# A graph-attention kernel: block numbers packed in one word for VectorE, statistics and weights inside the edge preparation, accumulator cleared by ScalarE

## The diff under test

VectorE's block numbers are no longer loaded from memory one by one: before the attention they are packed, 16 of a chunk in one integer (the first number, one bit for each step to the next unit, and the parity of the chunk), and VectorE loads that word once for each chunk and takes it apart with register operations. The statistics of the first 25 tiles of x, their scales and the columns that depend on the weights move from the head of the projection into the edge preparation; x is loaded in three parts instead of two. The accumulator is cleared by ScalarE with two copies of a zero column instead of a fill on VectorE. `rel` and `cut` are stored a second time or in another layout, one row for each of the 32 tiles of a chunk, and the loads of them that the attention did first are issued in the projection, with the load of the block numbers. `cut` loses a padding column.

```diff
+X_PARTS = ((0, 12), (12, LN_HALF), (LN_HALF, NT - 1))
 def prepare_edges(nc, k):   # SyncE
                 sp.dma_start(k.rel_rows.rearrange("(g p e) -> p g e", p=P, e=P), rel_bf[:, :, :]).then_inc(stored, 16)
+                for a in range(P // T):
+                    sp.dma_start(k.rel_chunks.rearrange("t (g a) e -> a t g e", a=P // T)[a],
+                                 rel_bf[a * T:(a + 1) * T]).then_inc(stored, 16)
                 sp.wait_ge(rel_ready, 4)
-                sp.dma_start(k.cut_rows.rearrange("(g p e) -> p g e", p=P, e=P), cut_bf[:, :, :]).then_inc(stored, 16)
+                for a in range(P // T):
+                    sp.dma_start(k.cut_chunks.rearrange("t (g a) e -> a t g e", a=P // T)[a],
+                                 cut_bf[a * T:(a + 1) * T]).then_inc(stored, 16)
...
             def _(act):
+                load_x(0)
                 act.dma_start(k.att_all[:, :], ...)
...
+                load_x(1)
+                load_x(2)
...
+                act.wait_ge(patterned, 1)
+                for a, b in ((0, NT // 2), (NT // 2, NT)):
+                    nc.scalar.copy(k.acc[:, a:b, :], k.iota_row[:, 0:1][:, :, None].to_broadcast([P, b - a, XW]))
+                    if a == 0:
+                        give_root(nc, k, act, k.ln_tmp[:, 1, 0:LN_HALF], k.ln_tmp[:, 0, 0:LN_HALF])
...
             def _(dve):
-                nc.vector.memset(k.acc[:, :, :], 0.0)
+                dve.wait_ge(k.x_in[0], 16)
+                for t in range(*X_PARTS[0]):
+                    measure(nc, k, t)
+                dve.wait_ge(k.w_in, 16 * (1 + 2 * DH))
+                # the loop over a, h and the att_ext columns, moved here from project_nodes
+                dve.wait_ge(k.x_in[1], 16)
+                for t in range(*X_PARTS[1]):
+                    measure(nc, k, t)
 
                 dve.wait_ge(picked[0], 16 * SG)
...
                 nc.vector.tensor_scalar(cut_bf[:, :, 1:P], cut_bf[:, :, 1:P], -NEG, None, ALU.mult).then_inc(rel_ready, 1)
+                scales(nc, k, dve, link, 0, LN_HALF)
                 dve.wait_ge(picked[1], 16 * SG)
 
+def measure(nc, k, t):
+    nc.vector.bn_stats(k.ln_stats[:, bass.ds(t, 1), :], k.x_all[:, bass.ds(t, 1), :]).then_inc(k.stat_done, 1)
+
+def scales(nc, k, dve, link, a, b):
+    dve.wait_ge(k.stat_done, b)
+    norm_scale(nc, link, k.ln_stats[:, a:b], k.ln_mean[:, a:b], k.ln_rstd[:, a:b], k.ln_tmp[:, :, a:b],
+               lambda var: ask_root(nc, k, dve, var))
 
 def project_nodes(nc, k):   # SyncE
+                sp.dma_start(k.blocks[:, :], k.block_rows[:, 0:NCH * NU]).then_inc(k.fixed, 16)
+                for h in range(H):
+                    for out, rows in ((k.rel_r, k.rel_chunks), (k.cut, k.cut_chunks)):
+                        sp.dma_start(out[h * T:(h + 1) * T], rows[:, 0:NCH, :]).then_inc(k.fixed, 16)
                 tiles(sp, NTP, RING, RING, store)
+                sp.wait_ge(k.fixed, 16 * (1 + 2 * H))
 
+ADD = 27
+WORD_BASE = 64
+WORD_HALF = WORD_BASE * 2 ** (NU - 1)
+
+def pack_blocks(nc, k, link, rows, bits, bit):
+    flat = rows[:, :, :].rearrange("o c h -> o (c h)")
+    nc.vector.memset(rows[:, 0:2, :], 0.0)
+    link(nc.vector.memset(rows[:, NCH:, :], float(NT - 1)))
+    nc.vector.tensor_copy(flat[:, ADD:ADD + NCH * NU], k.blocks[:, :])
+    link(nc.vector.memset(bit[:, 0:1], float(WORD_BASE // 2)))
+    for h in range(1, NU):
+        link(nc.vector.tensor_scalar(bit[:, h:h + 1], bit[:, h - 1:h], 2.0, None, ALU.mult))
+    link(nc.vector.tensor_tensor(bits[:, :, 1:NU], rows[:, :, 1:NU], rows[:, :, 0:NU - 1], ALU.subtract))
+    link(nc.vector.tensor_tensor(bits[:, :, 1:NU], bits[:, :, 1:NU], bit[:, None, 1:NU].to_broadcast([1, NCH + 2, NU - 1]),
+                                 ALU.mult))
+    link(nc.vector.tensor_copy(bits[:, :, 0], rows[:, :, 0]))
+    link(nc.vector.tensor_reduce(rows[:, :, 0], bits[:, :, :], AX.X, ALU.add))
+    nc.vector.scalar_tensor_tensor(k.words[:, :], k.parity[:, 0:NCH + 2], float(WORD_HALF), rows[:, :, 0],
+                                   ALU.mult, ALU.add)
+
+def blocks_of(word):
+    block, blocks = (word & (WORD_BASE - 1)).with_bounds(min_val=0, max_val=NT - 1), []
+    for h in range(NU):
+        if h:
+            block = (block + ((word >> (5 + h)) & 1)).with_bounds(min_val=0, max_val=NT - 1)
+        blocks.append(block)
+    return blocks
 
 def attend(nc, k):   # SyncE
-                    sp.dma_start(k.blocks[:, :], k.block_rows[:, 0:NCH * NU]).then_inc(blocks_in, 16)
-                    for h in range(H):
-                        sp.dma_start(rel_r[h * T:(h + 1) * T], k.rel_rows[0:SLOTS * P].rearrange(...)).then_inc(fixed, 16)
-                        sp.dma_start(cut[h * T:(h + 1) * T, :, 0:P], k.cut_rows[0:SLOTS * P].rearrange(...)).then_inc(fixed, 16)
...
             def _(dve):
-                dve.wait_ge(fixed, 32 * H)
+                pack_blocks(nc, k, link_on(dve, k), rows, bits, bit)
...
                 def step(c):
+                    word = nc.values_load_multi_w_load_instructions(k.words[:, bass.ds(c, 1)], engines=[mybir.EngineType.DVE],
+                                                                    min_val=0, max_val=2 * WORD_HALF - 1)[1][0]
+                    blocks = blocks_of(word)
...
-                                  for s in ring_half(mybir.EngineType.DVE, c)]
+                                  for s in (odd, (odd + 1) & 1)]
                     for h in range(NU):
                         sums = behind(c, h, ADD)
-                        if sums:
-                            block = load_blocks(nc, k, mybir.EngineType.DVE, sums[0] * NU + sums[2], 1)[0]
...
-                            add_up(sums[0], sums[2], block, not has_logits(c))
+                            add_up(sums[0], sums[2], blocks[h], not has_logits(c))
```

More of the change, by code:

```diff
@@ L177, in prepare_edges @@
         blank = sb("p_blank", [1, 2])
+        w_att = sb("w_att", [P, 2, 2, D])
         padded, loaded, iotas = sem("p_padded"), sem("p_loaded"), sem("p_iotas")
@@ L217, in _ @@
                 sp.dma_start(k.rel_rows.rearrange("(g p e) -> p g e", p=P, e=P), rel_bf[:, :, :]).then_inc(stored, 16)
+                for a in range(P // T):
+                    sp.dma_start(k.rel_chunks.rearrange("t (g a) e -> a t g e", a=P // T)[a],
+                                 rel_bf[a * T:(a + 1) * T]).then_inc(stored, 16)
                 sp.wait_ge(rel_ready, 4)
-                sp.dma_start(k.cut_rows.rearrange("(g p e) -> p g e", p=P, e=P), cut_bf[:, :, :]).then_inc(stored, 16)
+                for a in range(P // T):
+                    sp.dma_start(k.cut_chunks.rearrange("t (g a) e -> a t g e", a=P // T)[a],
+                                 cut_bf[a * T:(a + 1) * T]).then_inc(stored, 16)
                 sp.wait_ge(gates_ready, 1)
                 sp.dma_start(k.gate_rows, gates[:, :]).then_inc(stored, 16)
-                sp.wait_ge(stored, 64)
+                sp.wait_ge(stored, 16 * (3 + 2 * (P // T)))
             @block.scalar
@@ L227, in _, with load_x @@
                 act.wait_ge(loaded, ALL_ROWS)
+                def load_x(i):
+                    a, b = X_PARTS[i]
+                    act.dma_start(k.x_all[:, a:b, :], k.x[a * P:b * P, :].rearrange("(t p) d -> p t d", p=P)).then_inc(k.x_in[i], 16)
+                load_x(0)
                 act.dma_start(k.att_all[:, :], k.att.rearrange("h c -> (h c)").partition_broadcast(P)).then_inc(k.w_in, 16)
@@ L232, in _ @@
                                       w[h * P:(h + 1) * P].rearrange("p (n c) -> p n c", c=C)).then_inc(k.w_in, 16)
-                for i, (a, b) in enumerate(((0, LN_HALF), (LN_HALF, NT - 1))):
-                    act.dma_start(k.x_all[:, a:b, :], k.x[a * P:b * P, :].rearrange("(t p) d -> p t d", p=P)).then_inc(k.x_in[i], 16)
+                load_x(1)
+                load_x(2)
                 act.wait_ge(padded, 3)
-                act.dma_start(k.x_all[0:NTAIL, NT - 1, :], k.x[(NT - 1) * P:N, :]).then_inc(k.x_in[1], 16)
+                act.dma_start(k.x_all[0:NTAIL, NT - 1, :], k.x[(NT - 1) * P:N, :]).then_inc(k.x_in[2], 16)
+                act.wait_ge(patterned, 1)
[3 more added lines that the diff above has]
+                        give_root(nc, k, act, k.ln_tmp[:, 1, 0:LN_HALF], k.ln_tmp[:, 0, 0:LN_HALF])
             @block.gpsimd
@@ L292, in _ @@
                 link(nc.vector.tensor_scalar(blk_at[:, :], blk[:, :], float(P), None, ALU.mult))
-                nc.vector.memset(k.acc[:, :, :], 0.0)
+                dve.wait_ge(k.x_in[0], 16)
+                for t in range(*X_PARTS[0]):
+                    measure(nc, k, t)
+                dve.wait_ge(k.w_in, 16 * (1 + 2 * DH))
+                for a in range(2):
+                    for h in range(DH):
+                        half = heads_of(k.w_ext[:, a, h, :])
+                        link(nc.vector.scalar_tensor_tensor(w_att[:, a, h, :].rearrange("p (h c) -> p h c", c=C),
+                                                            half[:, :, 0:C], SLOPE,
```

(74 more changed lines are left out.)

## What the kernel has to compute

```python
def _L0_gnn_ref(x, edge_index, W_l, W_r, att, ...):        # n = 6250 nodes, D = 256, H = 4 heads, C = 64
    loop = jnp.arange(n); src, dst = edge_index with loop appended to both   # 106250 edges
    xl = (x @ W_l).reshape(n, H, C)
    xr = (x @ W_r).reshape(n, H, C)
    feat = xl[src] + xr[dst]
    feat = jnp.where(feat >= 0, feat, 0.2 * feat)
    logits = jnp.einsum('ehc,hc->eh', feat, att)
    seg_max = jax.ops.segment_max(logits, dst, num_segments=n)
    ex = jnp.exp(logits - seg_max[dst])
    alpha = ex / (jax.ops.segment_sum(ex, dst, num_segments=n)[dst] + 1e-16)
    out = jax.ops.segment_sum(alpha[:, :, None] * xl[src], dst, num_segments=n)
    h = _batchnorm(out.reshape(n, H * C) + bias + x, gamma1, beta1)
    return _batchnorm(jax.nn.relu(h @ W1 + b1) @ W2 + b2 + h, gamma2, beta2)

x = x + _L0_gnn_ref(_layernorm(x), edge_index, ...)         # src and dst are sorted by dst beforehand
x = x + _L0_ffn_ref(_layernorm(x), ...)                     # 8 experts, the 2 best of each token
```

## Baseline

| | before |
|---|---|
| time, median of 3 | 2511.21 us |
| profiled execution: its time, its span | 2509.61 us, 2507.3 us |
| busy: PE, PEld, DVE, ACT, POOL | 2118.3, 1762.4, 1603.9, 1222.9, 1287.1 us |

### Its profile

One profiled execution on the slowest core, in us unless ns is written; L12 is line 12 of the kernel. 1 busy time (PEld: TensorE's weight loads), 2 busy tenths in 40 slices (PEclk: granted clock), 3 DMA queues, 4 the chain that ended last, 5 costly groups with the idle time before them and its releaser, 6 DMA issues. The chain is left out here.

```text
span 2507.3 us, 47876 instructions
## 1 busy us (share of the span) xinstructions
PE 2118.3 (84%) x9585; PEld 1762.4 (70%) x9586; DVE 1603.9 (64%) x3444; ACT 1222.9 (49%) x3090; POOL 1287.1 (51%) x1265
## 2 busy tenths in 40 slices
PE   1877999999999999999999999549666399999960
PEld 0765787887887787787787787338566288888850
DVE  6655888888888888888888888874654201111104
ACT  0333666666666666666666666335423132222210
POOL 2236776666666666666666663650047612222220
PEclk9998999999999999999999999659655599999985
DMA  5468655555555555555555653440323444444429
GB/s 167 155 184 197 183 164 156 163 164 155 162 164 155 163 164 153 167 164 151 168 163 150 168 162 88 136 152 0 90 74 87 122 152 139 138 141 136 148 69 284
DMA packets 281859, 369.68 MB, mean 147 GB/s; under 512 B 58848, under 2 KB 225148, under 8 KB 281812
## 3 DMA queue, kind: packets, MB, share of 16 engines
q1 hardware_dynamic: 196299, 196.82, 26.6%
q0 software_dynamic: 63232, 152.33, 22.4%
q10 hardware_dynamic: 22280, 20.01, 2.5%
HBM read 312.82 MB, written 57.95 MB: 148 GB/s over the span
## 5 line engine op out<-in xcount | busy, mean ns | idle before, releaser
L720 POOL DMA_INDIRECT ring<-xl_rows,a_idx x928 | 927.7, 1000 | 433.0 <-issue 304.2
L1032 PE MATMUL a_f_ps<-a_xr_w,a_hot_n 128*128 128x268 f32 x1856 | 578.5, 393 | 33.5 <-ACT a_hot_n L786 28.6
L1034 PE MATMUL a_f_ps<-ring,ident 128*128 128x264 f32 x1856 | 565.7, 387 | 0.0
L1045 PE MATMUL a_o_ps<-ring,a_hot_e 128*128 128x264 f32 x1856 | 494.3, 390 | 21.9 <-DVE acc L932 17.7
L902 DVE SCALAR_TENSOR_TENSOR a_pos<-a_f_ps,att_ext 128x528 f32<-128x528 f32 x464 | 326.7, 704 | 184.5 <-PE a_f_ps L1034 154.6
L1032 PEld LDWEIGHTS a_f_ps<-a_xr_w,a_hot_n 128*128 128x128 f32 x1856 | 346.0, 190 | 95.6 <-issue 40.4
L1045 PEld LDWEIGHTS a_o_ps<-ring,a_hot_e 128*128 128x128 f32 x1856 | 344.0, 190 | 91.2 <-issue 30.5
L1034 PEld LDWEIGHTS a_f_ps<-ring,ident 128*128 128x128 f32 x1856 | 353.3, 190 | 66.8
L912 DVE TENSOR_REDUCE a_lg<-a_pos 128x8 f32<-128x528 f32 x464 | 322.9, 696 | 0.8
L920 DVE TENSOR_TENSOR ring<-ring (+1 forms) x464 | 316.1, 681 | 0.0
L796 ACT ACTIVATE a_far_e<-iota_row,a_near_rel 128x128 f32<-128x128 f32 x928 | 296.1, 391 | 1.2
(11 more groups left out here) (298 smaller groups left out, 2197.7 us busy)
## 6 DMA issues: line engine op xcount, KB each, us to landing
a_xr_w<-xr_rows SPq DMA_DIRECT2D x464, 134.0 KB
a_rel_bc<-rel_rows SPq DMA_DIRECT2D x232, 128.0 KB
x_w<-in_L_ffn_W_dram SPq DMA_DIRECT2D x56, 512.0 KB, 3.9
ring<-xl_rows,a_idx POOLq DMA_INDIRECT x928
ring<-disp_rows SPq DMA_DIRECT2D x56, 257.0 KB, 2.7
ring<-moe_rows SPq DMA_DIRECT2D x10, 1120.0 KB
xr_rows<-xr_sb SPq DMA_DIRECT2D x50, 134.0 KB, 1.9
xl_rows<-xl_sb SPq DMA_DIRECT2D x50, 132.0 KB, 1.9
```

The costliest lines, as they stand in the source:

```text
L720: nc.gpsimd.indirect_dma_start(xl_e[:, p * T + 2 * h + u, :], None, k.xl_rows, bass.IndirectOffsetOnAxis(ap=idx[:, p, 2 * h + u:2 * h + u ...
L1032: nc.tensor.matmul(f_ps[:, g, u, 0:XRW], hot_n[:, j % 2, 2 * g + u, :], xr_w[:, h % XR, :], start=True, stop=False)
L1034: last = nc.tensor.matmul(f_ps[:, g, u, 0:XW], k.ident[:, :], xl_e[:, p * T + 2 * h + u, :], start=False, stop=True)
L1045: last = nc.tensor.matmul(o_ps[:, hh % 2, 0:XW], hot_e[:, j % 2, 2 * g + u, :], xl_e[:, pp * T + 2 * hh + u, :], start=(u == 0), stop=(u = ...
```

## A guess before measuring

VectorE was taken to limit the preparation, late transfers the attention's start, and TensorE the attention (1187.17 of 1217 us busy). 2511.2 - 13.5 - 15 - 5 gave about 2478 us, range 2461 to 2494.

## Measured

New time over old: 0.9707, so faster.

The changed kernel takes 2438.56 us (median of 8 runs, 2437.1 to 2439.86) against 2512.12 us for the kernel before in the same comparison: a ratio of 0.9707, 95% interval 0.9696 to 0.9717. That is 73.6 us less. The direction was forecast, the size was not: 2478 us with a range from 2461 to 2494 had been predicted. The profiled execution has a span of 2434.8 us.

What follows compares the result with a forecast made beforehand.

Steps and rivals of the forecast that it cites:

- the preparation: Edge preparation: statistics, weight columns and scales move to where VectorE cleared the accumulator or idled; net gain about 13.5 us.
- the 2 to 3 us taken back: Edge preparation: loss because VectorE waits for 25 tiles of x before the first gather and SyncE has eight more stores.
- the start of the attention: Between projection and attention: transfers moved under the projection put the first matmul near 189, not 203.92; gain about 15 us.
- The packing: Before the attention's first matmul: about 25 small VectorE operations ahead of the signal TensorE waits for, estimated at 7 us.
- the attention, 5 us forecast: Attention: one register load less per unit, in the few places where TensorE waits for VectorE, may be worth 5 us.
- the bound: Attention: TensorE is busy 1187.17 of 1217 us, so a lighter VectorE gives back at most part of 30 us.
- the price of the loads: Attention: one register load less per unit was valued at 5 us in all.
- The danger named: Chunk heads: unpacking 16 block numbers in a burst loses 1.2 us in each of 29 chunks, 35 us; slower had 0.04.

## Review

### Why the prediction was right in direction and wrong in size

**What caused the result.** The kernel became 73.6 us faster, and two thirds of that, 49.0 us, come from VectorE's block numbers alone: the kernel before with nothing but the packed words takes 2461.5 us, and the changed kernel with nothing but the loads put back takes 2485.8 us, 47.3 more. The loads cost time because of where they stood. In a chunk of the attention VectorE is slower than TensorE in the units that also hold the softmax (in one of them TensorE waits 0.59 us for VectorE's addition), and there a load of a register stood ahead of the instruction that takes TensorE's sums out of PSUM. VectorE had nothing more queued behind the softmax operation before the load, and the next instruction came 0.47 to 0.49 us later than without the load, at three places in a chunk (0.81 instead of 0.34 us from start to start, 0.61 instead of 0.12, 0.82 instead of 0.34). At the head of a chunk three loads in a row held the first instruction up by 0.9 us (it comes 1.07 us behind the start of TensorE's transposes with three loads, 0.20 with the one of the word). Together that is 2.3 us for each chunk, of which TensorE felt 1.9: the period fell from 47.2 to 45.3 us. With the same number of loads, but each placed behind that instruction, the kernel took 2455.9 us, so 29.9 of the 47.3 us were the place of the block numbers' loads and not their number; the two loads of the parity at the head of a chunk cost 13.0 us when put back alone. The 17.4 us that stay with the loads placed behind were not divided further.

That the operation before is short is not enough for a pause. At a fourth place in the kernel before, a load stands just so behind an operation of 0.27 us, and the next unit's instruction follows 0.20 us behind its start:

```profile
723.97 0.27 DVE L990 SCALAR_TENSOR_TENSOR a_expo<-a_cut,a_expo 128x128 f32<-128x128 f32 x1
724.17 0.69 DVE L902 SCALAR_TENSOR_TENSOR a_pos<-a_f_ps,att_ext 128x528 f32<-128x528 f32 x1
```

By the kernel's text, at the three places with a pause the part of the softmax ends with an operation that had itself to wait for an earlier one of VectorE's; at the fourth it does not. That this is the condition is read from these four places and was not tested by a run.

**Right in size, in part by luck: the preparation.** The prediction took 13.5 us for the statistics, weight columns and scales that move under the waits of the edge preparation. The first normalisation moved from 64.79 to 51.19 us, 13.6 us earlier; the 2 to 3 us taken back are there too (VectorE's last operation of the preparation starts at 48.66 instead of 45.99). The reason given for them is not the one that the trace shows. VectorE was to be held up by the tiles of x before it reads the first gather; it has done the 25 statistics by 29.2 us and then waits 3.45 us for that gather. GpSimd starts it 3.5 us later, because the store of the edge lists that it waits for lands later, though it is issued no later (7.33 us, 7.68 before); before and then after:

```profile
14.39 1.16 POOL L251 DMA_INDIRECT p_slot_i<-dst_tab,p_tile_i  x1 [12.44 <-DMA src_tab<-p_rows_i]
```

```profile
17.87 1.16 POOL L268 DMA_INDIRECT p_slot_i<-dst_tab,p_tile_i  x1 [15.92 <-DMA src_tab<-p_rows_i]
```

The first part of x is now issued at 6.89 us, beside these stores, which is the likely cause and was not tested. So it is partly luck that this term fits. (SyncE has seven more stores, not the eight that were counted.)

**Right in size, with one reason wrong: the start of the attention.** About 15 us were forecast between the first normalisation and the first matmul, and 15.4 came. But the sum behind it does not come out: index copy, gather and broadcast were to take 6 us and the packing 7, and the first matmul at 189 stands 8.4 us behind the opening of the queue, which is neither their sum nor the longer of the two. Measured are 8.0 us (166.94 to 174.94). The packing was put on the path, and it does last 5.7 us (167.00 to 172.67), yet the first matmul waited last for a gather. With the loads put back, and so without the packing, it came 7.0 us behind the opening of the queue (167.28 to 174.34). The packing is worth at most about 0.9 us there, and the transfers take most of what had been charged to it.

**Missed: the first chunk gives 6.1 us back.** From its first matmul to its softmax the first chunk grew from 34.4 to 40.5 us. In the kernel before, GpSimd had ten gathers ready, from 181.66 to 192.93, long before TensorE began at 203.92; now TensorE catches up with them. GpSimd starts one each 1.25 us and a unit needs two, so 2.5 us, while a unit costs TensorE 1.8 us as long as it has no sums to do yet (its starts in the undisturbed part of this chunk, 183.24 and 185.04). TensorE's first waits of this chunk in the changed kernel's timeline show it:

```profile
191.14 0.69 PE L1079 MATMUL a_f_ps<-a_xr_w,a_hot_n 128*128 128x268 f32 x2 [0.56 <-issue]
...
195.01 0.69 PE L1079 MATMUL a_f_ps<-a_xr_w,a_hot_n 128*128 128x268 f32 x2 [1.84 <-DMA ring<-xl_rows,a_idx]
...
204.85 1.23 PE L1079 MATMUL a_f_ps<-a_xr_w,a_hot_n 128*128 128x268 f32 x2 [2.33 <-ACT a_hot_n L831]
```

The granted clock of the stretch was 0.89 of full speed, against 0.94 before, and after the last of these waits a pair of records again takes 1.1 us instead of 0.6. So 29.0 us at the head became 22.9, and with all that was moved, but the loads as before, the kernel gained 24.6 us. The loss goes with the early start and not with the words: with the words alone the first chunk took 35.2 us, with everything moved but the loads put back 42.0. How the 6.1 us divide between gathers, the one-hot's wait and the clock was not separated.

**Wrong: the attention, 5 us forecast and 48.1 measured.** Two steps failed. The first was the bound: the prediction read 1187 us busy of 1217 as "at most part of 30 us". TensorE's busy time is not its work. In a run of matmuls two records start 0.22 us apart, and each is shown 0.39 us long, so a pause of up to 0.17 us disappears and each longer one is shown too short. In a chunk of the kernel before, the records leave 47.18 - 46.19 = 0.99 us idle, while the same 16 units without VectorE's pauses take 1.87 us less; over the 1217 us window that is about 48 us of pauses (1217 / 47.18 x 1.87), not 30. The Trainium skill, page "Perfetto Trace Analysis", section "Per-engine timelines", says that the profiler estimates the end of a matmul from its size and does not observe it; the trace agrees, by the 0.39 us shown for records that follow each other at 0.22.

The second failed step was the price of the loads: 5 us for some 460 of them, "in the few places where TensorE waits for VectorE", without a price for one load or a count of the places; only VectorE's mean share of 85% busy (1037 of 1217 us) stood beside it. The places were the right ones and the price was not. In most other units VectorE waits for TensorE (0.42 us ahead of the unit, with the loads and without them) and a load costs nothing; in the units with the softmax it has no reserve, and a load makes the next instruction 0.48 us late at three places of a chunk, and three loads 0.9 us at its head, where 5 us over 29 chunks allowed 0.17 us for all of them. The Trainium skill, page "DMA: Bandwidth & Descriptors", section "Latency and other measured facts", gives about 600 ns as the floor of a tensor_load. The runs here show the 0.47 to 0.49 us by which the next instruction is late; no run shows a whole load, nor that this one is what the page means. By the page's figure an estimate for the three places would be 3 x 0.6 x 29 = 52 us.

**The danger named did not come.** A burst of register operations at the head of a chunk was to cost 1.2 us. VectorE shows no such burst: the first instruction of a chunk stands 0.20 us behind the start of TensorE's transposes, against 1.07 before, and in the units the distances are those of the kernel whose loads were placed behind (0.34 us from the scan's start to the next unit's first instruction in both).

### What to carry to other kernels

Judge a load of a register by the place where it stands: behind queued work it was hidden here, and ahead of an instruction with nothing queued, on the engine that is the slowest at that moment, it cost close to half a microsecond. Moving it behind the next long instruction, or packing several numbers in one word, are two ways out of the same delay. And bound what TensorE can still gain by the distances between starts of one unit's matmuls, set beside those of an undisturbed unit, not by its busy share.

### What the runs showed that was not expected

- A load of one number into VectorE's registers delays the next instruction by 0.47 to 0.49 us when nothing is queued ahead of it, and the profile labels this pause "issue" or, at the head of a chunk, with the engine whose semaphore came last. The register operations that take the number out of a word cause no visible pause in its place.
- When the attention is freed of these pauses, TensorE is shown busy for 45.31 of 45.31 us in a chunk: the same matmuls at the same granted clock had been shown 98% busy (46.19 of 47.18 us) while 4% of the time was lost.
- GpSimd's gathers of 128 rows start 1.25 us apart (0.95 us each and 0.30 us between); an earlier start of TensorE runs into that rate in the first chunk.
